# Four search windows for five, and a threshold one place nearer, in a top-k attention kernel

## The chip, the cores and the metric

One core of one Trainium2 chip runs the whole program. The metric is the device time of one execution in microseconds (us), as the median of several runs. Five engines work side by side and meet only at semaphores: PE (matrix multiplies), DVE (the vector engine), ACT (the scalar engine), POOL and SP, which here mostly issue transfers.

## The reference, cut to what matters

The block is a vision layer over 16 images of 56 x 56 tokens with 64 channels: attention on merged tokens, then a mixture of eight experts. The change is inside the attention. Half of the 3,136 tokens of an image are kept, some of these are merged, and 1,097 remain. For each of 16 x 8 = 128 heads, with 8 channels each:

```
qkv = (x_merge @ W_qkv)                          # Mn = 1097 tokens, 784 merged targets + 313 left alone
attn = einsum('bhqd,bhkd->bhqk', q, k) * SCALE   # 1097 x 1097 scores per head
top_k = Mn // 8                                  # 137
kth = top_k(attn, top_k)[0][..., -1:]            # the 137th largest score of each row
attn = where(attn >= kth, attn, -inf)
x_attn = softmax(attn) @ v
```

So each of the 128 x 1097 = 140,416 rows needs its exact 137th largest score. The inputs are fixed, so the scores are the same in every run.

## The kernel before, in words

The program has stages one after the other: constants, rank, merge, attend, project, experts. The change is in `attend`. It works through the 128 heads as a pipeline: a step is one pass of the loop body, and in one step different engines are at up to three neighbouring heads. A head's 1,097 query rows lie in nine tiles of 122 rows (one row a partition), each 1,097 scores long (`a_s`). The first steps and the last ones are written out; the others run in a loop whose body holds four steps.

How the 137th largest score is found, per head:

1. An estimate from mean and deviation of the row (`aim`) gives a first threshold. ACT counts how many scores lie above it (`count`, L1274: a pass over the row with Sign and a running sum). DVE moves the threshold by the miss times a slope (`move`, L1333 and L1335). The number of scores that the threshold shall have above it is `AIM`: 137 - 8 = 129. This is done twice, and a third count (into `a_signs`) tells exactly how many scores the final threshold `te` has above it. 137 less this number is called D here: the wanted score is the D-th largest below `te`.
2. `window` (L1343): DVE makes `a_below`, each score less `te`, with everything above `te` put far down.
3. `nearest` (L1350): the row of 1,097 is cut at `EDGES` into five windows of 219 or 220, and a MAX8 instruction takes the eight largest of each: 40 candidates per row (`a_near`).
4. `order` (L1360, L1362, L1365) takes the 16 largest of the candidates in order, by MAX8, MATCH_REPLACE and MAX8 again, and `search` (L1370 to L1389) picks the D-th of them.
5. `search` also tests whether this was sound. A row is bad if D is under 1 or over 16, or if in some window even the eighth of its eight candidates is larger than the picked score (then a ninth could be too), or if the picked score is far from `te` or tied. PE sums the bad rows of each of the nine tiles (L1244), and DVE reads the sums into registers.
6. For each tile with at least one bad row DVE runs `repair`: it takes the whole 1,097 apart eight at a time by 18 MAX8 and 17 MATCH_REPLACE over the full width. With no bad tile a branch goes round all that.
7. DVE and ACT mark the scores under the 137th (`a_drops`), and only then is `settled` raised, on which PE waits to start the head's softmax matmuls (`fill`).

DVE's order in a step is: windows and nearest of the nine tiles with `move`, `normalise` and `split_peak` between them, order, search, four of the drops, the branch (or the repair), and then `evacuate` (L1417): the next head's scores out of PSUM, nine tiles of 512 + 585. ACT has in a step 27 counting passes, 15 exponentials (L1266) and five drops (L1291).

Of the kernel before, what the change touches and what calls it, by code (L numbers as in the profile page):

```python
# [34 lines left out]
MN = NU + ND  # L35
H, HD = 8, C // 8
TOPK = MN // 8
SCALE = float(HD) ** -0.5
QP, QT = 122, 9
# [12 lines left out]
OP = 96  # L52
PARTS = 3
WIN = 8
AIM = TOPK - 8
Z_AIM = 1.185
SLOPE = 1.0 / (MN * 0.2061)
BIG = 1.0e30
# [40 lines left out]
def tensors(nc, ctx):  # L99
    def sb(name, shape, dt=F32):  # L100
        return ctx.enter_context(nc.sbuf_tensor(name, shape, dt))

    def ps(name, shape, dt=F32):
        return ctx.enter_context(nc.psum_tensor(name, shape, dt))

    def sem(name):
        return ctx.enter_context(nc.semaphore(name))

    return sb, ps, sem
# [900 lines left out]
TRIPLES = QT // CHUNKS  # L1010
SPENT = [1, 2, 2, 3, 3]
READY = {1: 0, 2: 1, 4: 2}
EDGES = [0, 220, 439, 658, 878, MN]
FIFTHS = len(EDGES) - 1
HALF = 512
FIRST_TILES = 5
COUNTS = 3
# [11 lines left out]
def attend(nc, k, d):  # L1029
# [3 lines left out]
    with ExitStack() as ctx:  # L1033
        sb, ps, sem = tensors(nc, ctx)
# [19 lines left out]
        peaks = sb("a_peaks", [QP, 2, QT])  # L1054
        peak = sb("a_peak", [QP, QT])
        cut = sb("a_cut", [QT, 2, QP], BF16)
        near = sb("a_near", [QP, QT, FIFTHS, WIN])
        rest = sb("a_rest", [QP, QT, FIFTHS * WIN])
        cand = sb("a_cand", [QP, QT, 2 * WIN])
        pick = sb("a_pick", [QP, QT, 2 * WIN])  # L1060
        kth = sb("a_kth", [QP, QT])
# [21 lines left out]
        def wait(eng, s, value):  # L1083

            if not isinstance(value, int) or value > 0:
                eng.wait_ge(s, value)
# [237 lines left out]
        def _(dve):  # L1324
            link = Chain(dve, k.chain)

            def move(s, p, r, half):
# [4 lines left out]
                wait(dve, counted[r], QT * s + n)  # L1332
                link.then(dve.scalar_tensor_tensor(out=moved[:, at], in0=sums[r][:, at], scalar=float(2 * AIM - MN),  # L1333
                                                   in1=slope, op0=ALU.add, op1=ALU.mult))
# [11 lines left out]

            def nearest(t, behind):
                dve.wait_ge(k.chain, link.n - behind)
                for g in range(FIFTHS):
                    mx = dve.max(near[:, t, g, :], below[t % 3][:, EDGES[g]:EDGES[g + 1]])  # L1350
                    if g == 0:
                        mx.then_inc(windowed, 1)
                    else:
                        link.after(mx, 9)
# [83 lines left out]
            def step(s, p, old, last, late, now, ahead):  # L1438
# [6 lines left out]
                for t in range(QT):  # L1445
                    if late:
                        if t < QT - 1:
                            window(l, o, t + 1)
                        nearest(t, t < QT - 1)
                    if now and t == 0:  # L1450
                        move(s, p, 0, 1)
                    if old and t == 2:
                        normalise(s, p)
                    if now and t == 3:
                        split_peak(s)
                    if now and t == 4:
                        move(s, p, 1, 0)
                    if now and t == 7:
                        move(s, p, 1, 1)
# [517 lines left out]
def launch_program(nc, d, upto=9, debug=None):  # L1977
    with ExitStack() as ctx:
# [34 lines left out]
        d.peak = nc.dram_tensor("peak", [2 * B * H, MP], BF16).ap()  # L2013
        d.xbuf = nc.dram_tensor("xbuf", [DUMP + B * N, XW], F32).ap()
        stages = [constants, rank, merge, attend, project, experts][:upto]
        for stage in stages:
            stage(nc, k, d)
# [28 lines left out]
```

## Time and profile before

| | before |
|---|---|
| median of 3 runs | 10785.67 us (10768.06 to 10800.21) |
| the profiled execution | 10785.67 us, of which its span is 10783.9 us |
| DVE busy | 8632.9 us (80%) |
| PE busy | 8031.3 us (74%) |
| ACT busy | 7589.9 us (70%) |
| searches of a head (L1389) | 128, the first at 2444.0 us, the last at 9214.3 us |

The three engines' busy times are of the whole span; the attend stage is roughly from 2,400 to 9,260 us of it. A row of a timeline gives the start, the duration and the instruction, and in square brackets how long the engine stood idle before it and for whom. DVE instructions overlap at their ends, so the time from one start to the next is shorter than the duration.

### The profile page before, as it was taken

The numbers are of one execution on the slowest core, as the hardware profiler recorded it, in microseconds if no ns is written. First come the engines' busy times: TensorE is split into PE (matmuls) and PEld (weight loads), VectorE is DVE, ScalarE is ACT, GpSimd is POOL, SyncE is SP. The second block draws the span as 40 slices with busy tenths as digits, with TensorE's granted clock in tenths as the row PEclk, the third lists the DMA queues.
The fourth block names the chain that finished last, engine by engine and source line by source line (L and its number), as shares of the span: only waits on it lengthen the run. The fifth ranks groups of instructions, "written<-read, shape, count | busy, mean of one in ns | idle before, by whom it ended". The sixth has DMA issues, their size and how long they took to land. (4 is left out here: it accounts for less than half of the span.)

```text
span 10783.9 us, 168092 instructions
## 1 busy us (share of the span) xinstructions
PE 8031.3 (74%) x45265; PEld 5243.9 (49%) x45265; DVE 8632.9 (80%) x26258; ACT 7589.9 (70%) x12361; POOL 2352.2 (22%) x1944
## 2 busy tenths in 40 slices
PE   6776688867767777777787877885867678542998
PEld 6666455544434444444444444443434344442887
DVE  7888466659999999999999999998988999553443
ACT  5767122239979999999999999997979799321222
POOL 4666121210000000000000000000000000476767
PEclk9999865655656666666666666666656666555555
DMA  3332011100000000000000000000000000343111
GB/s 106 89 89 84 21 24 25 27 24 14 19 12 19 14 18 19 16 18 18 16 19 18 15 18 19 15 17 12 18 14 16 15 16 15 79 105 75 51 56 43
DMA packets 669928, 352.48 MB, mean 33 GB/s; under 512 B 587281, under 2 KB 605680, under 8 KB 665056
## 3 DMA queue, kind: packets, MB, share of 16 engines
q1 hardware_dynamic: 607920, 242.84, 10.5%
q0 software_dynamic: 58624, 60.72, 2.1%
q10 hardware_dynamic: 2384, 37.11, 0.9%
q8 instruction: 441, 7.23, 0.3%
q14 instruction: 559, 4.58, 0.1%
HBM read 200.20 MB, written 147.72 MB: 32 GB/s over the span
## 5 line engine op out<-in xcount | busy, mean ns | idle before, releaser
L1185 PE MATMUL a_psT<-a_qt,a_kt 74*122 74x366 bf16 x3456 | 1566.8, 453 | 807.3 <-ACT a_pT L1266 607.0
L1350 DVE MAX8 a_near<-a_below 122x8 f32<-122x219 f32 (+1 forms) x5760 | 1768.3, 373 | 0.1
L1188 PEld LDWEIGHTS a_psT<-a_weigh,a_drops 122*122 122x122 bf16 x10368 | 1585.2, 192 | 195.5
L1266 ACT ACTIVATE a_pT<-a_psT 122x732 f32<-122x732 f32 (+1 forms) x1920 | 1369.2, 713 | 433.4 <-PE a_psT L1188 428.7
L1343 DVE SCALAR_TENSOR_TENSOR a_below<-a_s,a_te,a_signs 122x1097 f32<-122x1097 f32 x1152 | 1547.5, 1353 | 140.7 <-remote 139.9
L1274 ACT ACTIVATE a_junk<-a_s,a_aim 122x1097 bf16<-122x1097 f32 x1152 | 1376.9, 1203 | 284.2 <-DVE a_s L1417 284.2
L1188 PE MATMUL a_psT<-a_weigh,a_drops 122*122 122x122 bf16 x10368 | 1534.7, 275 | 0.0
L1201 PE MATMUL a_psO<-a_pT,a_v 122*32 122x366 f32 x6912 | 1412.6, 703 | 0.0
L1274 ACT ACTIVATE a_signs<-a_s,a_te 122x1097 bf16<-122x1097 f32 x1152 | 1400.0, 1218 | 4.9 <-DVE a_te L1335 4.9
L1274 ACT ACTIVATE a_junk<-a_s,a_te 122x1097 bf16<-122x1097 f32 x1152 | 1387.3, 1207 | 0.0
L1515 POOL DMA_DIRECT2D a_dst<-o x15 | 13.8, 918 | 6184.4 <-DMA o<-a_o 6184.4
L1185 PEld LDWEIGHTS a_psT<-a_qt,a_kt 74*122 74x122 bf16 x3456 | 620.6, 180 | 1516.6 <-issue 1500.2
L1417 DVE TENSOR_SCALAR_CACHE_REDUCE a_s<-a_psS 122x512 f32<-122x512 f32 (+1 forms) x1280 | 890.5, 726 | 200.7 <-PE a_psS L1168 115.6
L301 ACT ACTIVATE r_spill<-r_greater 112x3136 bf16<-112x3136 bf16 (+26 forms) x432 | 687.0, 1591 | 321.7 <-DVE r_greater L477 321.6
L382 POOL DMA_INDIRECT xs<-r_xl,r_idx x448 | 674.4, 1505 | 419.5 <-DVE r_idx L499 287.9
L1291 ACT ACTIVATE a_drops<-a_s,a_raw 122x1097 bf16<-122x1097 f32 x640 | 716.8, 1198 | 3.4 <-DVE a_bad L1389 3.4
L359 PE MATMUL r_pk<-r_minus,r_greater 112*112 112x1 bf16 x6048 | 601.1, 232 | 147.0 <-DVE r_greater L477 139.8
L1417 DVE TENSOR_SCALAR_CACHE_REDUCE a_s<-a_psT 122x512 f32<-122x512 f32 (+1 forms) x1024 | 703.2, 725 | 0.0
L359 PEld LDWEIGHTS r_pk<-r_minus,r_greater 112*112 112x112 bf16 x6048 | 584.5, 211 | 166.9 <-issue 159.3
L1157 PE MATMUL a_psS<-a_k,a_q 72*122 72x512 bf16 x640 | 415.2, 649 | 306.5 <-DVE a_s L1417 272.6
L1970 POOL DMA_INDIRECT out<-e_yo,e_ids x560 | 570.8, 1019 | 269.5 <-issue 159.3
L477 DVE TENSOR_SCALAR r_greater<-r_bc,r_rk 112x3136 bf16<-112x3136 f32 (+26 forms) x432 | 474.0, 1097 | 50.6 <-DMA r_bc<-pr 28.0
(375 smaller groups left out, 14377.0 us busy)
## 6 DMA issues: line engine op xcount, KB each, us to landing
xbuf<-r_blank ACTq DMA_DIRECT2D x16, 1990.6 KB
e_xg<-xbuf SPq DMA_DIRECT2D x56, 568.8 KB
r_bc<-pr SPq DMA_DIRECT2D x16, 1372.0 KB, 7.1
a_k<-kT SPq DMA_DIRECT2D x384, 51.5 KB
a_q<-qT SPq DMA_DIRECT2D x384, 51.5 KB
a_kt<-kT SPq DMA_DIRECT2D x384, 51.5 KB
a_qt<-qT SPq DMA_DIRECT2D x384, 51.5 KB
r_xt<-in_x SPq DMA_DIRECT2D x16, 784.0 KB
```

The lines of the kernel that those rows point to most:

```text
L301: act.activation(spill[(u + j) % 2][:, j * TP:N], greater[j % MARKS][:, j * TP:N], ACT.Copy, accum_out=cnt[:, 1, j:j + 1]).then_inc(row_co ...
L359: mm = pe.matmul(pk[:, m:m + 1], greater[j % MARKS][:, m * TP:(m + 1) * TP], minus[:, :], start=False, stop=m == NT - 1 and j == NT - 2)
L382: pool.indirect_dma_start(out=d.xs, out_offset=bass.IndirectOffsetOnAxis(ap=idxs[u][:, j:j + 1], axis=0), in_=xls[u][:, j, :], in_offset=N ...
L1185: pe.matmul(out[:, x, 0:CW], kt[q][:, u * QP:(u + 1) * QP], qt[q][:, c * CW:(c + 1) * CW], start=True, stop=False)
L1188: mm = pe.matmul(out[:, x, t * QP:(t + 1) * QP], drops[:, c * CT + t, u * QP:(u + 1) * QP], weigh[:, :], start=False, stop=t == CT - 1)
L1201: mm = pe.matmul(psO[at:at + VC, 0:CW], vh[q][:, u, :], pT[(PER * c + u // 2) % RING][:, u % 2, :], start=g == 0, stop=g == TRIPLES - 1)
L1266: act.activation(pT[j % RING][:, 0:w, :], psT[(q + j) % 2][:, 0:w, 0:CW], ACT.Exp).then_inc(exped, 1)
L1274: act.activation(out[:, :], s_[:, t, :], ACT.Sign, bias=at[:, t:t + 1], scale=-1.0, accum_out=total[:, t:t + 1]).then_inc(counted[r], 1)
L1291: act.activation(drops[:, m, 0:MN], sc[o][:, m, :], ACT.Relu, bias=raw[:, m:m + 1], scale=-1.0).then_inc(act_masked, 1)
L1343: dve.scalar_tensor_tensor(out=below[t % 3][:, :], in0=sc[o][:, t, :], scalar=te[o][:, t:t + 1], in1=signs[t][:, :], op0=ALU.subtract, op1 ...
L1350: mx = dve.max(near[:, t, g, :], below[t % 3][:, EDGES[g]:EDGES[g + 1]])
L1417: dve.tensor_scalar(sc[o][:, t, a:b], banks[i][:, 0:b - a], 1.0, None, ALU.mult, ALU.max, accum_out=peaks[:, i, t:t + 1]).then_inc(evacuat ...
```

## The change

`AIM` goes from 137 - 8 to 137 - 7: the threshold search aims at 130 scores above `te`, where it aimed at 129. The row is cut into four windows of 275, 274, 274 and 274 where there were five, so `a_near` holds 32 candidates per row where it held 40.

```diff
-AIM = TOPK - 8
+AIM = TOPK - 7
-EDGES = [0, 220, 439, 658, 878, MN]
-FIFTHS = len(EDGES) - 1
+EDGES = [0, 275, 549, 823, MN]
+QUARTERS = len(EDGES) - 1
-        near = sb("a_near", [QP, QT, FIFTHS, WIN])
-        rest = sb("a_rest", [QP, QT, FIFTHS * WIN])
+        near = sb("a_near", [QP, QT, QUARTERS, WIN])
+        rest = sb("a_rest", [QP, QT, QUARTERS * WIN])
             def nearest(t, behind):
                 dve.wait_ge(k.chain, link.n - behind)
-                for g in range(FIFTHS):
+                for g in range(QUARTERS):
                     mx = dve.max(near[:, t, g, :], below[t % 3][:, EDGES[g]:EDGES[g + 1]])
```

DVE's rows in the loop of attend, at the end of the nine tiles and the start of `order`, before:

```order
L1343 SCALAR_TENSOR_TENSOR a_below<-a_s,a_te,a_signs 122x1097
L1350 MAX a_near<-a_below 122x8 x5
L1333 SCALAR_TENSOR_TENSOR a_moved<-a_sums,stat 122x4
L1335 SCALAR_TENSOR_TENSOR a_te<-a_moved,a_te 122x4
L1350 MAX a_near<-a_below 122x8 x5
L1360 MAX a_cand<-a_near 122x8 x9
L1362 MATCH_REPLACE a_rest<-a_cand,a_near 122x40 x9
```

and the same place of the changed kernel:

```order
L1343 SCALAR_TENSOR_TENSOR a_below<-a_s,a_te,a_signs 122x1097
L1350 MAX a_near<-a_below 122x8 x4
L1333 SCALAR_TENSOR_TENSOR a_moved<-a_sums,stat 122x4
L1335 SCALAR_TENSOR_TENSOR a_te<-a_moved,a_te 122x4
L1350 MAX a_near<-a_below 122x8 x4
L1360 MAX a_cand<-a_near 122x8 x9
L1362 MATCH_REPLACE a_rest<-a_cand,a_near 122x32 x9
```

Nothing moves to another place or engine: a tile has one MAX8 less, and the nine MATCH_REPLACE of `order` are 32 wide. The rows of PE and ACT are the same in both programs. The repair's code is unchanged.

## Rows read from the trace of the kernel before

**Rows 1.** Busy us in two stretches of attend; then clock, DMA share, GB/s.

```profile
core 0: us, PE busy (x) PEld busy (x) DVE busy (x) ACT busy (x) POOL busy (x), PEclk, DMA share, GB/s
2960.00:3480.00 520.00, 364.98 (x1866) 204.68 (x1866) 472.90 (x1501) 424.28 (x681) 24.00 (x22) 0.59 0.07 14
3480.00:4000.00 520.00, 412.68 (x2125) 228.74 (x2119) 484.62 (x1653) 488.70 (x781) 24.22 (x22) 0.62 0.08 17
```

**Rows 2.** Timeline of DVE in a regular step (start us, duration us, idle before).

```profile
5047.94 1.54 DVE L1350 MAX8 a_near<-a_below 122x8 f32<-122x220 f32 x5
5049.39 1.35 DVE L1343 SCALAR_TENSOR_TENSOR a_below<-a_s,a_te,a_signs 122x1097 f32<-122x1097 f32 x1
...
5068.82 1.01 DVE L1360 MAX8 a_cand<-a_near 122x8 f32<-122x40 f32 x9
5069.75 0.07 DVE L1362 MATCH_VALUE_LOAD a_rest<-a_cand,a_near 122x8 f32 x1
...
5071.26 1.00 DVE L1365 MAX8 a_cand<-a_rest 122x8 f32<-122x40 f32 x9
...
5075.44 0.16 DVE L1389 TENSOR_REDUCE a_bad<-a_bad 122x1 f32<-122x9 f32 x1
...
5079.39 0.69 DVE L1417 TENSOR_SCALAR_CACHE_REDUCE a_s<-a_psS 122x512 f32<-122x512 f32 x1 [0.76 <-PE a_psS L1157]
...
5080.90 0.77 DVE L1417 TENSOR_SCALAR_CACHE_REDUCE a_s<-a_psS 122x585 f32<-122x585 f32 x1 [0.81 <-PE a_psS L1168]
```

**Rows 3.** Timeline of PE at the end of the same step.

```profile
5075.75 0.20 PE L1244 MATMUL a_psS<-a_bad,ones 122*1 122x10 f32 x2 [2.40 <-DVE a_bad L1389]
...
5078.13 0.68 PE L1157 MATMUL a_psS<-a_k,a_q 72*122 72x512 bf16 x1
```

**Rows 4.** Timeline of ACT in the same step.

```profile
5056.68 0.78 ACT L1266 ACTIVATE a_pT<-a_psT 122x732 f32<-122x732 f32 x1 [1.12 <-PE a_psT L1188]
...
5076.87 0.48 ACT L1266 ACTIVATE a_pT<-a_psT 122x366 f32<-122x366 f32 x1 [0.33 <-PE a_psT L1188]
```

**Rows 5.** Who DVE waited for, 4580 to 4786 us (us, times, longest).

```profile
DVE a_below L1343 <- remote: 4.8, 4, 3.8
DVE a_s L1417 <- PE a_psS L1168: 3.3, 4, 1.1
DVE a_s L1417 <- PE a_psS L1157: 2.0, 4, 0.8
```

**Rows 6.** Who ACT waited for, the same four steps.

```profile
ACT a_pT L1266 <- PE a_psT L1188: 13.1, 13, 1.9
```

**Rows 7.** L1397, the first of a repair (min/median/max ns, first and last start).

```profile
L1397 DVE COPY a_below<-a_s x4: 732/732/733, 2964.1 to 8361.1; 122x1097 f32 x4
```

**Rows 8.** Timeline of DVE at the first repair and at the fourth.

```profile
2964.14 0.73 DVE L1397 COPY a_below<-a_s 122x1097 f32 x1 [9.06 <-issue]
...
3015.93 0.79 DVE L1407 TENSOR_SCALAR a_drops<-a_s,a_cand  x1 [0.16 <-DVE a_cand L1406]
3021.79 0.69 DVE L1417 TENSOR_SCALAR_CACHE_REDUCE a_s<-a_psS 122x512 f32<-122x512 f32 x1 [5.06 <-issue]
...
8361.09 0.73 DVE L1397 COPY a_below<-a_s 122x1097 f32 x1 [13.45 <-issue]
```

**Rows 9.** ACT after the first repair.

```profile
3023.21 1.21 ACT L1274 ACTIVATE a_junk<-a_s,a_aim 122x1097 bf16<-122x1097 f32 x1 [62.73 <-DVE a_s L1417]
```

**Rows 10.** Starts of L1389 (once a head): to the first repair, around it, around the fourth.

```profile
L1389 DVE TENSOR_REDUCE a_bad<-a_bad x11: 161/162/163, 2444.0 to 2951.9; 122x1 f32<-122x9 f32 x11
L1389 DVE TENSOR_REDUCE a_bad<-a_bad x2: 161/161/161, 2951.9 to 3071.4; 122x1 f32<-122x9 f32 x2
L1389 DVE TENSOR_REDUCE a_bad<-a_bad x2: 161/161/161, 8344.4 to 8460.4; 122x1 f32<-122x9 f32 x2
```

**Rows 11.** The same for two heads without a repair.

```profile
L1389 DVE TENSOR_REDUCE a_bad<-a_bad x2: 163/163/163, 4613.4 to 4664.1; 122x1 f32<-122x9 f32 x2
L1389 DVE TENSOR_REDUCE a_bad<-a_bad x2: 163/163/163, 4664.1 to 4718.1; 122x1 f32<-122x9 f32 x2
```

## The prediction

> **What bounds the kernel now.** I read the busy time by stretches first, then a step of each engine's timeline, then who waited for whom, and last the searches of all heads. In a stretch of attend without repairs DVE is busy 484.6 of 520 us (93%) and ACT 488.7 (94%), PE 412.7 [rows 1]. Both of the first two are nearly full, so the question is who waits for whom. In four regular steps DVE waits some 10 us: 4.8 at a step's first `window`, 3.3 and 2.0 for PE's first score matmuls [rows 5]. The wait for PE is DVE's own doing: PE stood idle 2.40 us for `a_bad`, DVE's last search instruction, and then had one slot of the softmax to do before it scored [rows 3]; DVE waits 0.76 us at its end [rows 2]. So the step's chain runs through DVE. ACT waits 13.1 us in those four steps, all for PE's `fill` [rows 6], at two kinds of place: at the fifth or sixth exponential, which follows DVE's `normalise` (behind the third tile's `nearest`), and at the last, 0.33 us here [rows 4], whose `fill` comes behind the flag sum and thus again behind DVE's search. In between ACT runs its passes without a gap. A step is 50.7 us, or 54.0 where the loop starts its body again [rows 11].
>
> Four times in 128 heads it is quite different: a tile had a bad row and was repaired [rows 7]. From one search to the next it then took 119.5 us at the first repair, 116.0 at the fourth [rows 10], and 116.0 and 115.8 at the two between. The first falls on a step with the loop's restart, so its excess is 119.5 - 54.0 = 65.5, the fourth's 116.0 - 50.7 = 65.3; the mean of the four is 65.3 us. It is all exposed: `settled` and `evacuate` stand behind the repair on DVE, so PE and ACT stop too (ACT 62.73 us [rows 9]). Its parts at the first: 9.06 us idle at the entry, 3016.72 - 2964.14 = 52.6 of DVE work, 5.06 idle behind it [rows 8]; at the fourth the entry is 13.45. The stretch with the first repair shows the same loss: ACT busy 424 instead of 489 us [rows 1].
>
> The searches up to the first repaired one are eleven [rows 10], so counting from 0 the repaired heads are 10, and by the same count 95, 105 and 111.
>
> **The change, part one: less DVE work per step.** Five MAX8 start 1.45 us before the next instruction (5047.94 to 5049.39), 0.290 each at 219.4 columns; nine MAX8 of 40 columns take 0.93 (5068.82 to 5069.75), 0.103 each [rows 2]. That is (0.290 - 0.103) / (219.4 - 40) = 1.041 ns per column and 0.062 us for an instruction as such. Four windows read the same 1,097 columns, so a tile saves one 0.062, and nine tiles 0.56 us. In `order` the nine first MAX8, nine MATCH_REPLACE and nine last MAX8 lose 8 columns each: 27 x 8 x 1.041 ns = 0.22; the reduction over `a_near` (L1371) loses 9: 0.01. Together 0.79 us per head, 101 us over 128 heads, 0.9%.
>
> How much of it arrives? DVE's chain gets all of it. ACT's own chain starts anew at `normalise`, behind three tiles' `nearest`, so it moves by 3 x 0.062 = 0.19 only; but it has its wait of 0.33 us before the last exponential to give, so that it follows to about 0.5 before it becomes the bound, and a bit further in steps in which the wait is longer. Lower end: only the 0.19 arrives, 24 us in all. Upper end: 0.79, 101 us. I take 0.6, as ACT's rows are nearest to that: 77 us saved.
>
> The Trainium skill gives, in "Vector Engine (DVE) Microarchitecture Reference", section "Measured stream behaviour on trn2", about 75 ns an instruction after overlap, where the rows give 62; the slope of 1.04 ns per column agrees. By its figure the upper end would be about 15 us larger.
>
> **Part two: how many tiles need a repair.** The profile cannot show this for the new numbers; but the inputs are fixed, and the test is arithmetic. I worked it out from the reference's inputs in float32, by the kernel's lines: the ranking and merging, scores, estimate, two moves, count, candidates, the test of each row. With the numbers of before this gives four bad tiles, in heads 10, 95, 105 and 111: the same four that the trace shows [rows 7, 10]. D, the place of the wanted score below the threshold, is distributed over the 140,416 rows so:
>
> | D | 0 or less | 1 | 2 | 9 | 10 | 11 | 12 | 13 | 14 | 15 | 16 | over 16 |
> |---|---|---|---|---|---|---|---|---|---|---|---|---|
> | before | 0 | 9 | 38 | 27045 | 9500 | 3055 | 852 | 211 | 62 | 9 | 4 | 1 |
> | after | 6 | 29 | 147 | 10388 | 3316 | 1099 | 296 | 77 | 13 | 6 | 0 | 0 |
>
> The mean moves from 8.0 to 7.1, the deviation stays 1.24. A window is bad if 8 of the D - 1 better scores fall into it. If they fell evenly, the chance for D = 11 (ten of them) would be 5 x [45 x 0.2^8 x 0.8^2 + 10 x 0.2^9 x 0.8 + 0.2^10] = 0.00039 with five windows, and 0.0017 with four: over four times as much. Summed over the table before: 4.6 rows with five windows, 19 with four. The move of the aim shall undo this: the rows with D of 11 or more fall from 4,194 to 1,491, and even shares give 6.7. But at the other end six rows now have D = 0: they have 137 or more scores above the threshold, and the search among those below it finds nothing. 6.7 + 6 = 12.7; the direct working, which knows where the scores lie, gives 7 + 6 = 13 bad tiles, all in different heads: 1, 10, 25, 28, 75, 92, 96, 101, 103, 104, 119, 126, 127. Its parts: four windows with the old aim give 22, the new aim with five windows gives 6. Rounding makes this not quite sure: nearly equal token scores can change places in the ranking. In twelve workings with noise of one part in 10 million on these, before had 4 to 8 bad tiles and after 10 to 14; in the six that had just the four of the trace, after had 11 to 14.
>
> A repair's price stays: its code and widths are unchanged. 9 more cost 9 x 65.3 = 588 us. Bounds for one: 52.6 if entry and exit were hidden, 52.6 + 13.45 + 5.06 = 71.1 with the longest of each [rows 8]; 473 to 640 us for nine. Those of heads 126 and 127 fall into steps without `evacuate`, but PE still waits for `settled`, so I take the full price.
>
> The entry's idle time could be thought to vanish when repairs come closer together. In the Trainium skill, "Runtime: NRT & Kernel Launch", section "Instruction fetch mechanics", a taken branch to a page that is not loaded costs a fetch by DMA, and only two pages are held; by that rule every repair pays it anew, however near the last one was. The trace agrees so far, with 9.06 and 13.45 us [rows 8]. With resident code the nine would cost about 100 us less.
>
> **Sum.** The profiled execution took 10785.7 us: its span of 10783.9 and 1.8 around it; it is also the median. 10785.7 + 588 - 77 = 11297 us, 4.7% slower.
>
> **The rivals.** *The repairs stay few* (4 to 6): the aim makes up for the missing window on the chip, and only part one is left: 10785.7 - 77 = 10709 us, or with the ends 10685 to 10762; this is the side of faster. For it: the tail of D over 10 does fall to a third. Against it: my working names the chip's four heads exactly. It decides from six tiles on: two more repairs cost 131 us, more than all that can be saved. *The repairs are many more* (20 or so), as if the aim's move did not bring D down: 18 x 65.3 - 77, about 11884. Against it: the aim enters `move` as a plain number. *Part one gives nothing, or costs*, because ACT or the loop's restart binds: 11374; with the restart (4.8 us in four steps, so 1.2 per step, 150 us in all) longer by a fifth, 30 more. This is inside the range. *The repairs of near heads are cheaper* (52.6 each): 11182, also inside.
>
> **How the numbers follow.** More repairs, 10 to 15: 0.91. Few: 0.05, of which 0.01 at about six with no change. 7 to 9: 0.02. Twenty: 0.02. Within the first case 11 to 14 tiles give 7 x 65.3 - 77 = +380 to 10 x 65.3 - 77 = +576; with a price of 64 and 101 saved at the low end, and only 24 saved at the high, +347 to +629; 11 is itself rare, ten would be +315. Range 11130 to 11420. A measurement of this kernel tells about 0.3% (32 us) from no change. Faster by more than that: 0.04; within: 0.01; slower: 0.95.
>
> **What would show it.** Right: L1397 13 times (11 to 14), in the heads named; L1350 4,608 times, with 0.347 us from start to start; the clean step near 50.1 us; ACT's wait before its last exponential nearly gone; 65 us more at each repair. Wrong: L1397 six times or fewer, or the excess of a repair far from 65.

## The result and the profile after

The changed kernel takes 11276.0 us (median of 4 runs, 11227.1 to 11288.1), the kernel before 10776.9 (10751.4 to 10800.2): ratio 1.0472, 95% interval 1.0447 to 1.0498, slower by 4.7%. The forecast was 11297 us.

The execution that was profiled first took 11,987 us, longer than every timed one, with long waits also in stages that the change does not touch, so its steps are not compared; the rows below are from a second profiled execution of the same kernel, whose span is in line with the timed runs. Both agree on the repairs.

The first rows of that profile, the span and the busy us of each engine (share of the span, number of instructions):

```profile
span 11298.5 us, 168121 instructions
PE 8040.6 (71%) x45265; PEld 5255.1 (47%) x45265; DVE 8967.7 (79%) x25592; ACT 7592.7 (67%) x12361; POOL 2334.2 (21%) x1944
```

PE and ACT are as busy as before. DVE has 666 instructions less and yet 335 us more work: nine MAX8 fewer in each of 128 heads are more than outweighed in time by the 18 MAX8 and 17 MATCH_REPLACE of full width in each of nine more repairs. The first instruction of a repair, the MAX8 of the four windows, and the searches of the 128 heads (duration min/median/max in ns, first and last start):

```profile
L1397 DVE COPY a_below<-a_s x13: 732/733/734, 2497.5 to 9637.9; 122x1097 f32 x13
L1350 DVE MAX8 a_near<-a_below x4608: 415/428/449, 2408.8 to 9621.6; 122x8 f32<-122x275 f32 x192
L1389 DVE TENSOR_REDUCE a_bad<-a_bad x128: 161/162/164, 2438.0 to 9628.5; 122x1 f32<-122x9 f32 x128
```

13 repairs stand where there were four [rows 7]. From the first search to the last it is 7190.5 us, before 6770.3 (2444.0 to 9214.3): 420 us more, and the thirteenth repair, of head 127, lies behind the last of these searches and adds to that. Two heads with a repair, and one without, by the starts of L1389 on either side:

```profile
L1389 DVE TENSOR_REDUCE a_bad<-a_bad x2: 161/162/163, 2486.3 to 2600.8; 122x1 f32<-122x9 f32 x2
L1389 DVE TENSOR_REDUCE a_bad<-a_bad x2: 161/162/163, 4682.3 to 4801.0; 122x1 f32<-122x9 f32 x2
L1389 DVE TENSOR_REDUCE a_bad<-a_bad x2: 161/162/163, 5205.8 to 5255.6; 122x1 f32<-122x9 f32 x2
```

114.5 and 118.7 us against 49.8. The last one is a fourth step of the loop body, and such a step took 50.9 before: the clean step did become shorter (all four kinds of step are under e1). In a clean step, five MAX8 in 1.45 us [rows 2] have become four in 1.39:

```profile
5076.07 1.48 DVE L1350 MAX8 a_near<-a_below 122x8 f32<-122x275 f32 x4
5077.46 1.35 DVE L1343 SCALAR_TENSOR_TENSOR a_below<-a_s,a_te,a_signs 122x1097 f32<-122x1097 f32 x1
```

(5077.46 - 5076.07) / 4 = 0.347 us each, the value that was forecast from the slope and the fixed part.

### The profile page after: what moved, and what is told of

The parts are those of the page before. It is cut to its first block and busy times, and to the rows that moved or that the text cites. A ratio compares the mean times of both kernels' runs of the same rounds, so it can differ in the third digit from the quotient of the medians.

```text
span 11986.8 us, 168121 instructions
## 1 busy us (share of the span) xinstructions
PE 8145.6 (68%) x45265; PEld 5303.1 (44%) x45265; DVE 8965.6 (75%) x25592; ACT 7583.6 (63%) x12361; POOL 2313.2 (19%) x1944
## 5 line engine op out<-in xcount | busy, mean ns | idle before, releaser
L1350 DVE MAX8 a_near<-a_below 122x8 f32<-122x274 f32 (+1 forms) x4608 | 1699.7, 430 | 0.1
L1417 DVE TENSOR_SCALAR_CACHE_REDUCE a_s<-a_psS 122x512 f32<-122x512 f32 (+1 forms) x1280 | 889.9, 726 | 262.1 <-PE a_psS L1168 114.5
L1970 POOL DMA_INDIRECT out<-e_yo,e_ids x560 | 545.2, 974 | 562.2 <-DVE e_yo L1963 392.7
L1948 DVE TENSOR_TENSOR e_v<-e_psY,e_b 112x320 f32<-112x320 f32 x112 | 55.1, 492 | 799.3 <-remote 453.0
```

The lines of the kernel that those rows point to most:

```text
L1417: dve.tensor_scalar(sc[o][:, t, a:b], banks[i][:, 0:b - a], 1.0, None, ALU.mult, ALU.max, accum_out=peaks[:, i, t:t + 1]).then_inc(evacuat ...
```

## The experiments

The theory: time = steps + repairs. A window less saves a fixed amount a head, each bad tile costs some 65 us, and the number of bad tiles follows from D's distribution. The rivals: the windows cost by themselves; the aim costs nothing, or only D's mean counts; a repair's price is mostly its entry and exit; part of the lost time comes back.

**e1: the changed kernel profiled again.** No edit.

> The changed kernel once more, for a second profile, since the first profiled execution was 710 us longer than the timed ones. If that length is of this one execution, its span is now near 11275 us, L1397 again starts 13 times in the same heads (1, 10, 20, 25, 28, 38, 66, 92, 96, 104, 119, 126, 127), and no step of the loop is 64.7 us long without a repair. If the changed code itself makes these steps long, they are there again, in the same heads. A regular step is then 49.6 to 49.9 us instead of 50.4 to 50.9.

Measured: 11300.3 us, span 11298.5. 13 repairs, in heads 1, 10, 20, 25, 28, 38, 66, 92, 96, 104, 119, 126 and 127, the same as in the first profile, and no step without a repair is over 53.5 us. So the steps of 64.7 us belonged to the one execution, and the repairs to the kernel. The four steps of the loop body are, where no repair falls into them, on average 49.58, 50.09, 52.82 and 49.74 us long, before 50.37, 50.65, 53.71 and 50.86.

**e2: four windows, the old aim.**

```diff
-AIM = TOPK - 7
+AIM = TOPK - 8
```

> The four windows with the old aim (137 - 8). Repair theory: worked out from the inputs, 22 bad tiles in 20 heads (21 to 25 with rounding). 16 heads more at 65.3 us, two tiles more within a head at some 54 us, less 100 us for the shorter steps: 10777 + 1045 + 108 - 100 = 11830 us. Rival, that the four windows cost by themselves (longer MAX8, another layout of the loop) and the repairs little: about the changed kernel's 11276 us, as the windows are the same.

Measured: 1.0989 of before (1.0962 to 1.1016), with before at 10777 about 11843 us; 11830 were expected. The trace has the 22 repairs of the working from the inputs:

```profile
L1397 DVE COPY a_below<-a_s x22: 732/733/734, 2501.9 to 10209.0; 122x1097 f32 x22
L1389 DVE TENSOR_REDUCE a_bad<-a_bad x2: 161/162/163, 7816.9 to 7985.3; 122x1 f32<-122x9 f32 x2
```

The second line is head 92, in which two tiles were bad: 168.4 us. The two repairs start at 7826.56 and 7881.24, 54.7 us apart. In e1 only the second of these two tiles was bad, and the step of head 92 took 116.5 us (7547.6 to 7664.1): a second tile in a head adds 52 us, no more than the work on it. The other head with two bad tiles, 95, took 169.0 us. The same trace shows what a repair costs beside another one. Heads 27 and 28, one after the other, were both repaired:

```profile
L1389 DVE TENSOR_REDUCE a_bad<-a_bad x3: 161/161/162, 4133.7 to 4366.2; 122x1 f32<-122x9 f32 x3
```

232.5 us for both steps, where two clean steps of these kinds take 49.7 + 49.6 = 99.3 (e6): 66.6 each, the full price. The rival of this run falls: with the same windows as the changed kernel it is 5% slower than that.

**e3: five windows, the new aim.**

```diff
-AIM = TOPK - 8
+AIM = TOPK - 7
```

> Five windows with the new aim (137 - 7). Repair theory: 6 bad tiles, now all with D of 0 or less (5 to 8 with rounding), two more than before: 10777 + 131 = 10908 us. Rival, that the aim is free and all of the loss comes with the windows: 10777 us.

Measured: 0.9991 (0.9972 to 1.0010). That is the number of the rival, no change. But the trace says why, and it is not the rival's reason:

```profile
L1397 DVE COPY a_below<-a_s x4: 732/732/734, 2939.9 to 7976.4; 122x1097 f32 x4
```

There are four repairs as before, where my working had six (5 to 8 with rounding), so the chip lies outside even that spread. They are not the same: heads 10, 66, 96 and 104, before 10, 95, 105 and 111. Even in head 10 it is another tile. Before a repair DVE goes through the tiles in order and loads the flag of each (L1483), and it loaded four flags before the repair of head 10 in the kernel before, and three in e3 (DVEq is DVE's sequencer, which runs the branches):

```profile
L1483 DVEq TENSOR_LOAD <-a_flag x4: 300/304/330, 2960.9 to 2963.6; - x4
```

```profile
L1483 DVEq TENSOR_LOAD <-a_flag x3: 300/308/332, 2937.5 to 2939.3; - x3
```

All four tiles that the old aim made bad are gone, and four others have come. The aim alone is an even exchange on this chip. The number of repairs again gives the time; it was the number that I had wrong by two.

**e4: five windows, the aim at 137 - 7.5.**

```diff
-AIM = TOPK - 8
+AIM = TOPK - 7.5
```

> Five windows with the aim halfway, 137 - 7.5 = 129.5. If both ends of D's distribution cost repairs, the least number lies between them: worked out from the inputs, 2 bad tiles instead of 4, thus 10777 - 131 = 10646 us, 1.2% faster than before. If rounding on the chip decides otherwise, 1 to 5 tiles: 10581 to 10842 us. If only the mean of D counted, it would lie between before and e3, not below both.

Measured: 0.9875 (0.9853 to 0.9898), two repairs, of heads 10 and 96, the tiles that e3 repairs there too. Faster than both e3 and before: the repairs are fewest between the two aims. That is what two ends of D's distribution would give, the four tiles of before being one end and the four of e3 the other. If only D's mean counted, this kernel would have come out the same as its two neighbours.

**e5 and e6: both kernels without the repair.**

```diff
-                    with dve.If(dve.value_load(flag[0:1, QT:QT + 1]) > 0):
+                    with dve.If(dve.value_load(flag[0:1, QT:QT + 1]) > 1000):
```

> The kernel before, but the repair is never entered (the four bad tiles keep their unsound threshold, so that part of the output is not the reference's). If a repair's price is all exposed, 4 x 65.3 = 261 us go: ratio to before 0.976. Rival, that part of the lost time comes back after a repair (the other engines run ahead): less than 261, down to 4 x 52.6 = 210 us, 0.980 to 0.981.

> The changed kernel with the repair never entered (13 bad tiles keep their unsound threshold). What is left against e5 is what the four windows save by themselves. By the prediction's 0.6 us a head it is 77 us faster than e5; by the step lengths of the second profile of the changed kernel (0.78, 0.55, 0.89 and 1.12 us less in the four steps of the loop) 0.84 x 128 = 107 us, thus 10777 - 261 - 107 = 10409 us, ratio to before 0.966. If ACT had become the bound, 24 us.

Measured: e5 0.9771 (0.9748 to 0.9795), e6 0.9656 (0.9632 to 0.9681). The searches of e5, then of e6:

```profile
L1389 DVE TENSOR_REDUCE a_bad<-a_bad x128: 161/162/164, 2436.2 to 8944.6; 122x1 f32<-122x9 f32 x128
```

```profile
L1389 DVE TENSOR_REDUCE a_bad<-a_bad x128: 161/162/165, 2435.7 to 8837.6; 122x1 f32<-122x9 f32 x128
```

6508.4 and 6401.9 us: the four windows save 106.5 us over 127 heads, 0.84 a head. With the repairs in, 6770.3 - 6508.4 = 261.9 for four, 65.5 each, and 7190.5 - 6401.9 = 788.6 for the twelve of e1 that lie between these searches, 65.7 each. Nothing of a repair comes back later; the rival of 52.6 each would have been 210 and 631. Whether ACT holds the saving back is in its waits from 4000 to 8000 us, e5 first and then e6:

```profile
ACT a_pT L1266 <- PE a_psT L1188: 240.4, 252, 2.7
```

```profile
ACT a_pT L1266 <- PE a_psT L1188: 178.7, 200, 2.2
```

240.4 us in some 78 steps are 3.1 a step, 178.7 in 79 are 2.3. ACT gave up 0.8 us of waiting and kept pace with DVE. By the timelines of this stretch it gave it up at two places: before the last exponential the mean wait fell from 0.60 to 0.09 us, before the fifth, which also stands behind DVE's `normalise`, from 1.12 to 0.76. The one of 1.12 us at the sixth is still there.

**e7: six windows, the old aim.**

```diff
-EDGES = [0, 220, 439, 658, 878, MN]
+EDGES = [0, 183, 366, 549, 732, 914, MN]
```

> Six windows with the old aim: the same exchange the other way. Worked out from the inputs, 1 bad tile instead of 4 (1 to 3 with rounding), and 0.84 us more a head: 10777 - 196 + 107 = 10688 us, ratio 0.992. If the windows decided nothing about repairs, four would be left: 10884 us, 1.010. It should be slower than e4 by some 40 us.

Measured: 0.9896 (0.9876 to 0.9915), one repair (head 111), and 2429.9 to 9085.9 between the searches: 6656.0 less 65.6 for the repair are 82 us more than e5, 0.65 a head, where 0.84 and 107 were expected; why it is less was not tested. At the old aim a window more gains 3 x 65.5 = 197 us of repairs and costs 82; a window less gains 107 and costs 18 repairs (e2), or nine with the new aim. That it should be slower than e4 these intervals do not show, as they overlap.

**e8: the changed kernel with a short repair.**

```diff
-                with dve.Fori(0, ((TOPK - 1) // WIN - 1) // 2):
+                with dve.Fori(0, 1):
```

> The changed kernel with the repair's loop run once and not 8 times, so that the threshold of the 13 repaired tiles is wrong. One turn of this loop is 5.84 us in the trace of before (2967.82 to 2973.66 us). If the repair is serial DVE work in front of everything: 13 x 7 x 5.84 = 531 us less than the changed kernel's 11276, thus 10745 us, and each of the 13 still pays 9 to 15 us of idle entry. If the price were mostly entry and exit (code loading, branches), it would fall by far less, under 200 us.

Measured: 0.9951 of before (0.9932 to 0.9971), thus 10724 us. Its trace has 13 repairs, and head 1 is now 73.7 us where it was 114.5:

```profile
L1389 DVE TENSOR_REDUCE a_bad<-a_bad x2: 163/163/163, 2483.3 to 2557.0; 122x1 f32<-122x9 f32 x2
```

114.5 - 73.7 = 40.8 us for seven turns, 5.83 each; expected were 5.84. Over all heads (2435.1 to 9135.5) it is 40.8 a repair too. The rest of the price, 24.9 us, is what work is left (11.7), entry and exit. The rival, that the price is mostly entry and exit, falls; the idle time before the repair is read again in the section on the prediction.

**e9 and e10: a second step of 0.55, beside e4 again.**

```diff
-STEP = (0.9, 0.5)
+STEP = (0.9, 0.55)
```

> Five windows, aim 137 - 7.5 as in e4, and the second move of the threshold takes 0.55 of the miss where it took 0.5. Repair theory: what matters is only how many of the 1152 tiles turn bad; by the working from the inputs 1 is left (0 to 2 with rounding), against 2 in e4. One repair less is 65 us: ratio to before about 0.982 (0 repairs: 0.976; 2: 0.988 as e4). A regular step must be as long as before.

> e4 once more on the same chip as e9, so that the two can be compared: ratio to before 0.9875 as in e4, with two repairs, of heads 10 and 96.

Measured: e9 0.9755 (0.9721 to 0.9788), e10 0.9891 (0.9860 to 0.9923). e9's trace has no L1397 at all, where one repair was expected (0 to 2), and its steps are as before (50.37, 50.63, 53.70, 50.84 us). No tile is bad any more, and the time is that of e5, in which the repair is never entered (0.9771). It beats both kernels: two numbers changed, no instruction, 2.4% less than before.

## Why the prediction was right, and where a term was not

- *What bounds the kernel.* Right: DVE's chain. A shorter search shortened the step (e5, e6), and a repair stops everything.
- *The work saved.* 0.347 us from start to start was met, 4,608 instructions too. The clean step was to be near 50.1 us; the kinds that took 50.4 to 50.9 before take 49.6 to 50.1.
- *How much of it arrives.* This is the term that was mis-sized. I took 0.6 us of 0.79, 77 us, as I thought that ACT would become the bound after about 0.5. Measured are 0.84 a head, 107 us, more than the upper end of 0.79. Two things were wrong in the 0.6. ACT's wait before the last exponential is 0.33 us in the step that I read but 0.71 and 0.75 in its neighbours and 0.60 on average, and one step is no measure for four. And I counted only that wait, but the one before the fifth exponential shrank as well, by 0.36 us (e5 and e6). The 0.05 above DVE's own work is in waits, mostly of the fourth kind of step (50.86 to 49.74); which of them, I did not settle.
- *How many repairs.* 13, as forecast. Of the heads, ten of thirteen were right; 20, 38 and 66 came in place of 75, 101 and 103. The two causes are split otherwise than I had it. Heads 10, 66, 96 and 104 are those of e3, in the same tiles, where the aim is new and the windows old, and none of them is repaired in e2, with the old aim: these four come with the aim. The other nine (1, 20, 25, 28, 38, 92, 119, 126, 127) are all repaired in e2, in the same tiles, where the windows are new and the aim old, and none in e3: they come with the windows. So nine tiles by the windows and four by the aim, not seven and six. That the nine are full windows and the four rows with D under 1 is an inference from the test; no run reads D, and a score tied with the threshold would also be flagged. The total of 13 came out exactly by luck, as two errors of two cancelled: six by the aim where there are four, the same miss as in e3, and seven by the windows where there are nine. The spread of 10 to 14 from the noise was the honest statement.
- *The price.* 65.3 forecast, 65.5 and 65.7 measured, on DVE's path in full. Nine more are 590 us. Its upper bound of 71.1 added the longest entry to the longest exit, which never fall together (see the entry below).
- *The sum.* 590 - 107 = 483 us against the 499 measured and the 511 forecast. By its parts the forecast was 28 us too high: 30 too little saved, less 2 of the price. The 16 us between 483 and 499 are inside the interval of the ratio, which is 482 to 537 us.
- *The rivals.* That the repairs stay few fell; that they would be twenty is what e2 shows without the aim's move. That near repairs are cheaper fell too: heads 27 and 28 in e2 lie side by side and cost 66.6 us each. Heads 126 and 127 of e1 also do, and the step of 126 was 101.1 us where it is 40.0 in e6, 61.1 more; that is 4 less than the others, in a step that takes out no scores, and why was not tested. Only a second tile of the same head was cheaper (52).
- *The entry.* Here the prediction read its rows wrongly. It took the 9.06 and 13.45 us before a repair's first instruction for the fetch of code that is not loaded. The timelines show something else in them. First DVE waits for ACT, as the program tells it to (`act_masked`, just inside the branch):

```profile
2954.88 5.60 ACT L1291 ACTIVATE a_drops<-a_s,a_raw 122x1097 bf16<-122x1097 f32 x5
```

DVE's branch (L1478) ends at 2955.37 us and its next row starts 0.03 us later; then nothing runs on DVE until 2960.51, 0.04 us after the end of these five drops. In all 59 repaired heads of the kernel before and of e1 to e4, e7, e8 and e10, DVE goes on 0.04 us after ACT's last drop. Then DVE goes through the nine tiles, a flag load of 0.30 us and a branch for each, 0.88 us a tile that is sound (up to 1.4 in some). The first repair is of the fourth tile, the fourth repair of the ninth:

```profile
L1483 DVEq TENSOR_LOAD <-a_flag x9: 299/307/325, 8353.4 to 8360.5; - x9
```

Five tiles more at 0.88 are the 4.4 us between 9.06 and 13.45. What the later tile adds in front it saves behind: entry and exit together are 14.12, 14.10, 13.95 and 14.06 us for the four of before. The second bad tile of a head has no wait for ACT and pays only for the sound tiles between, 2.25 us for one (head 92 of e2) and 5.25 for four (head 95). Over the 13 of e1 the idle time in front is 125.0 us, 9.6 each, from 6.36 to 15.45. The Trainium skill says in "Runtime: NRT & Kernel Launch", section "Instruction fetch mechanics", that a taken branch whose target is not in the loaded pages costs a fetch; no run here shows one at a repair, and nothing shows the 100 us that the prediction put on loaded code. Its sum did not lean on them, as it took the price of a repair whole.

## What to carry to other kernels

Where a cheap path has a costly way out, count how often it is taken before counting instructions: here a window less is worth 107 us and one way out costs 65, so the exchange is lost from the second repair on. When the inputs are known, that count can be worked out on paper with the program's own arithmetic, and checked against the trace of before by asking whether it names the very iterations that show up long. It is still an estimate: here it named the four of before exactly and was then off by two in e3 and by one in e9. And tune what decides how often: moving the aim by half a place and a step from 0.5 to 0.55 took away all four repairs, with no instruction changed.

## What was not expected of the hardware

The first profiled execution of the changed kernel was 710 us longer than the timed ones, with single waits such as 10.5 us on ACT and 3.4 on DVE for which I found no cause, and a run of the expert stage's L1948 from 10909.6 to 11953.9 us (1044 us; before 9974.4 to 10745.5, 771 us). In the second profile ACT has no wait near 10 us in attend outside the repairs, and it has 10454.9 to 11259.6 us (805 us) for the same run of L1948. Had I read the saving from that first trace, the loop's third kind of step would have seemed longer than before (54.66 against 53.71 us), where it is 52.82. The cause stays open.
